# The last chunk of a language-model tower: whole gate blocks, output sums and what follows by halves, the last gelu unit in two, four roundings on VectorE

**Profile.** The page is one execution under the profiler, slowest core; times in us unless marked ns, Lnnn a source line. Parts: engine busy times, 40 slices in busy tenths (PEclk is TensorE's granted clock), DMA queues, the critical chain, the costliest instruction groups (busy, mean ns, idle before and its releaser), DMA issues. The chain is left out here.

```text
span 498.8 us, 7298 instructions
## 1 busy us (share of the span) xinstructions
PE 471.2 (94%) x2456; PEld 397.3 (80%) x2456; DVE 386.5 (77%) x640; ACT 311.0 (62%) x492; POOL 130.3 (26%) x155
## 2 busy tenths in 40 slices
PE   7867999799999999999999999999999999899994
PEld 5544778578898889888898889888988888699993
DVE  5366567858988797879886989779887978768596
ACT  2375454499348954597439934894479644943880
POOL 1062150231522072206021332205220612000042
PEclk9887999899999999999999999999999999989999
DMA  7600000000001000100001000100010001000002
GB/s 231 245 1 1 1 1 0 0 2 1 1 1 43 1 1 1 43 0 0 0 6 37 0 0 0 42 0 0 0 42 0 0 0 42 0 1 2 1 0 84
DMA packets 7860, 10.35 MB, mean 21 GB/s; under 512 B 735, under 2 KB 6946, under 8 KB 7842
## 3 DMA queue, kind: packets, MB, share of 16 engines
q1 hardware_dynamic: 7842, 10.12, 6.1%
HBM read 5.93 MB, written 4.19 MB: 20 GB/s over the span
## 5 line engine op out<-in xcount | busy, mean ns | idle before, releaser
L543 PE MATMUL bank<-wout,sw 128*128 128x256 f32 x336 | 74.8, 379 | 0.0
L543 PEld LDWEIGHTS bank<-wout,sw 128*128 128x128 f32 x336 | 63.2, 190 | 8.9 <-issue 0.5
L527 PE MATMUL bank<-xt_a_hi,wgu_hi 128*128 128x512 f32 x168 | 69.6, 414 | 0.4 <-ACT arena L932 0.4
L527 PE MATMUL bank<-xt_a_lo,wgu_hi 128*128 128x512 f32 x168 | 65.5, 390 | 0.0
L527 PE MATMUL bank<-xt_a_hi,wgu_lo 128*128 128x512 f32 x168 | 65.5, 390 | 0.0
L1122 DVE TENSOR_TENSOR arena<-arena 128x1024 f32<-128x1024 f32 x29 | 36.5, 1259 | 22.3 <-ACT arena L808 22.3
L554 PE MATMUL bank<-wf_hi,ffn 128*128 128x256 f32 x192 | 46.2, 282 | 0.0
L554 PE MATMUL bank<-wf_lo,ffn 128*128 128x256 f32 x192 | 45.6, 279 | 0.0
L527 PE MATMUL bank<-xt_b_hi,wf_hi 128*128 128x512 f32 x112 | 44.9, 401 | 0.0
L527 PE MATMUL bank<-xt_b_lo,wf_hi 128*128 128x512 f32 x112 | 44.2, 395 | 0.0
L527 PE MATMUL bank<-xt_b_hi,wf_lo 128*128 128x512 f32 x112 | 44.2, 395 | 0.0
(11 more groups left out here) (167 smaller groups left out, 1097.2 us busy)
## 6 DMA issues: line engine op xcount, KB each, us to landing
out<-arena SPq DMA_DIRECT2D x7, 512.0 KB, 2.9
arena<-w_gu SPq DMA_DIRECT2D x1, 1536.0 KB, 8.4
arena<-f_w SPq DMA_DIRECT2D x1, 1024.0 KB, 12.2
st_w<-f_w SPq DMA_DIRECT2D x1, 1024.0 KB, 14.1
arena<-w_gvd SPq DMA_DIRECT2D x1, 768.0 KB, 4.8
arena<-w_out SPq DMA_DIRECT2D x1, 768.0 KB, 10.1
out<-arena SPq DMA_DIRECT2D x2, 256.0 KB, 2.1
arena<-ids SPq DMA_DIRECT2D x2, 128.0 KB, 3.4
```

Source lines behind the costliest of these rows:

```text
L527: mm = pe.matmul(dst, lhs, rhs, start=n == 0, stop=n == len(terms) - 1)
L543: mm = pe.matmul(dst, sw[:, a, rows_], wout[0][:, f, :], start=f == 0 and t % 2 == 0, stop=f == FS - 1 and t % 2 == 1, skip_group_check=True)
```

**Old kernel.**

- measured, median of 3: 500.31 us
- the profiled execution's own time: 500.58 us
- its span in the profile: 498.8 us
- PE busy (TensorE matmul): 471.2 us, 94%
- DVE busy (VectorE): 386.5 us, 77%
- ACT busy (ScalarE): 311.0 us, 62%
- POOL busy (GpSimd): 130.3 us, 26%
- granted TensorE clock, mean: 0.979

**Computes.**

```python
# attention-like block, its second half
xn = _rmsnorm(x, rms_ffn_w)
gate = jax.nn.silu(jnp.einsum('bsd,fd->bsf', xn, W_gate))      # F = 768
up = jnp.einsum('bsd,fd->bsf', xn, W_up)
x = x + jnp.einsum('bsf,df->bsd', gate * up, W_out)
...
# feed-forward, ff_dim = 1024
h = jnp.einsum('bsd,df->bsf', x, w1) + b1
h = float2fix(h, MANT_BITS)                 # round to 1/256
h = pwlin_gelu_basic(h, MANT_BITS, MANT_BITS)   # 33 breakpoints on [-4, 4]
h = float2fix(h, MANT_BITS)
out = jnp.einsum('bsf,fd->bsd', h, w2) + b2
return float2fix(out, MANT_BITS)
...
h = _L0_tok_ref(x, ...)
h = h + _L0_attn_ref(_layernorm(h, axis=-1), ...)
h = h + _L0_ffn_ref(_layernorm(h, axis=-1), ...)
```

**Change tried.** Gate and up products, tanh and swiglu of the last chunk run on whole blocks of 512 tokens (six steps instead of twelve), with the previous chunk's gelu steps placed between them as in the loop. Two of the six gated blocks are kept in x3, since the buffer sw holds four. The output sums are still made by halves, and so is all behind them. The first down product of the previous chunk is ahead of the f1 products, its second between the two halves. Of the first half's eight roundings to int16, four (the odd blocks) are on VectorE. The last of the four gelu units is handled as two of 512 columns, of which ScalarE makes both final roundings.

```diff
+        UNIT = (0, 0, 4), (1, 0, 4), (2, 0, 4), (3, 0, 2), (3, 2, 4)
...
+        def last_sw(f):
+            return sw[:, f] if f < RA else x3[:, f - RA]
+
+        def unit(buf, u):
+            q, lo, hi = UNIT[u]
+            return buf[:, lo * CH // 2:hi * CH // 2]
...
-            def half_gate_up(n):
-                half, f = divmod(n, FS)
-                for e in range(2):
-                    if n < 2:
-                        bank_free(pe, NCH, NCH, 2 * n + e)
-                    else:
-                        wait(pe, sw_rdy if e else sg_rdy, LAST, n - 1)
-                    m = e * FS + f
-                    half_product(mmb[(2 * n + e) % 4], wgu, slice(m * P, (m + 1) * P), xta, half).then_inc(gu_mm[0], 1)
-
-            def half_out(n):
-                half, f = divmod(n, FS)
-                wait(pe, sw_rdy, LAST, n + 1)
+            def half_out(half, f):
+                wait(pe, sw_rdy, LAST, f + 1)
                 for t in range(2):
-                    mm = pe.matmul(rowb[half][:, t * D:(t + 1) * D], sw8[:, n % 8, t * P:(t + 1) * P], wout[0][:, f, :],
+                    at = (2 * half + t) * P
+                    mm = pe.matmul(rowb[half][:, t * D:(t + 1) * D], last_sw(f)[:, at:at + P], wout[0][:, f, :],
                                    start=f == 0 and t == 0, stop=f == FS - 1 and t == 1, skip_group_check=True)
                 mm.then_inc(out_mm[0], 1)
 
@@ -687,18 +684,15 @@
                         mm = pe.transpose(trb[k][:, t * P:(t + 1) * P], xn[:, t, k * P:(k + 1) * P], ident[:])
                     mm.then_inc(t4_mm[0], 1)
 
-            def half_f1(half):
-                wait(pe, t4_hi, LAST, (half + 1) * KD)
-                wait(pe, t4_lo, LAST, (half + 1) * KD)
-                for b in range(FF):
-                    if b < 4:
-                        if half == 0:
-                            wait(pe, sw_rdy if b % 2 else sg_rdy, LAST, NH - 1 + b // 2)
-                        else:
-                            wait(pe, num_rdy, LAST, b + 5)
-                    else:
-                        wait(pe, num_rdy, LAST, half * FF + b - 3)
-                    half_product(mmb[b % 4], wf1, slice(b * P, (b + 1) * P), xtb, half).then_inc(f1_mm[0], 1)
+            def half_f1(half, b):
+                if half == 0 and b < 4:
+                    wait(pe, sw_rdy if b % 2 else sg_rdy, LAST, FS - 1 + b // 2)
+                elif half == 0 or b < 4:
+                    n = b - 4 if half == 0 else b + 4
+                    wait(pe, num_v if n % 2 else num_rdy, LAST, n // 2 + 1)
+                else:
+                    wait(pe, num_rdy, LAST, FF // 2 + b - 3)
+                half_product(mmb[b % 4], wf1, slice(b * P, (b + 1) * P), xtb, half).then_inc(f1_mm[0], 1)
...
@@ -713,7 +707,7 @@
 
                 wait(pe, h3_rdy, LAST, half + 1)
                 for b in range(FF):
-                    wait(pe, ffn_rdy, LAST, half * 2 + b // 4 + 1)
+                    wait(pe, ffn_rdy, LAST, half * 2 + b // 4 + 1 if half == 0 or b < 6 else len(UNIT))
                     for t in range(2):
                         for e in range(2):
                             at = b * CH // 2 + t * P
@@ -725,34 +719,35 @@
             def tail():
                 wait(pe, t3_hi, LAST, KD)
                 wait(pe, t3_lo, LAST, KD)
-                for n in range(4):
-                    half_gate_up(n)
-                wait(pe, h3_rdy, PREV, 2)
-                half_out(0)
-                half_out(1)
-                half_gate_up(4)
-                half_gate_up(5)
-                half_out(2)
-                half_out(3)
-                half_gate_up(6)
-                half_gate_up(7)
-                half_out(4)
-                half_out(5)
-                for n in range(8, NH):
-                    half_gate_up(n)
-                for n in range(6, 10):
-                    half_out(n)
+                for f in range(FS):
+                    gate_up(NCH, NCH, f)
+                    if f == 2:
+                        wait(pe, h3_rdy, PREV, 2)
+                    if f in (3, 5):
+                        half_out(0, f - 3)
+                        half_out(0, f - 2)
+                half_out(0, 4)
+                half_out(0, 5)
+                for f in range(FS):
+                    half_out(1, f)
                 half_to_columns(0)
-                half_out(10)
-                half_out(11)
-                half_f1(0)
-                half_to_columns(1)
                 wait(pe, ffn_rdy, PREV, FP)
                 wait(pe, h3_rdy, LAST, 1)
                 previous_down(0)
-                half_f1(1)
-                for t in range(1, NT):
-                    previous_down(t)
+                wait(pe, t4_hi, LAST, KD)
+                wait(pe, t4_lo, LAST, KD)
+                for b in range(6):
+                    half_f1(0, b)
+                half_to_columns(1)
+                for b in range(6, FF):
+                    half_f1(0, b)
+                previous_down(1)
+                wait(pe, t4_hi, LAST, 2 * KD)
+                wait(pe, t4_lo, LAST, 2 * KD)
+                for b in range(FF):
+                    half_f1(1, b)
+                previous_down(2)
+                previous_down(3)
                 last_down(0)
                 last_down(1)
 
...
@@ -962,70 +946,75 @@
                 nc.scalar.activation(num2[:, q, at:at + CH // 2], mmb[b % 4][:, 0:CH // 2], ACT.Identity,
                                      bias=f1_b[:, b:b + 1]).then_inc(num_rdy[0], 1)
 
-            def half_segments(q):
-
-                wait(act, num_rdy, LAST, 4 * q + 4)
+            def unit_segments(u):
+
+                q = UNIT[u][0]
+                if q < 2:
+                    wait(act, num_rdy, LAST, 2 * q + 2)
+                    wait(act, num_v, LAST, 2 * q + 2)
+                else:
+                    wait(act, num_rdy, LAST, FF // 2 + 4 * (q - 2) + UNIT[u][2])
                 wait(act, grid_rdy, LAST, q - RM + 1)
-                nc.scalar.activation(seg[:, q % RM], num2[:, q], ACT.Identity, scale=1.0 / SEG,
+                nc.scalar.activation(unit(seg[:, q % RM], u), unit(num2[:, q], u), ACT.Identity, scale=1.0 / SEG,
                                      bias=floor_t[:]).then_inc(seg_rdy[0], 1)
 
-            def half_values(q):
-
-                wait(act, interp_rdy, LAST, q + 1)
-                wait(act, ffn_rdy, LAST, q)
-                nc.scalar.activation(last_x[q // 2][:, q % 2 * 2 * CH:(q % 2 + 1) * 2 * CH], grid[:, q % RG, 0].bitcast(I32),
-                                     ACT.Copy, scale=1.0 / QUANT).then_inc(ffn_rdy[0], 1)
+            def unit_grid(u, e):
+
+                q = UNIT[u][0]
+                g = unit(grid[:, q % RG, e], u)
+                if e == 0:
+                    wait(act, seg_rdy, LAST, u + 1)
+                    wait(act, ffn_rdy, LAST, q - RG + 1)
+                    nc.scalar.activation(g, unit(seg[:, q % RM], u), ACT.Gelu, scale=SEG / QUANT)
+                else:
+                    nc.scalar.activation(g, unit(seg[:, q % RM], u), ACT.Gelu, scale=SEG / QUANT,
+                                         bias=quarter[:]).then_inc(grid_rdy[0], 1)
+
+            def unit_values(u):
+
+                q = UNIT[u][0]
+                wait(act, interp_rdy, LAST, u + 1)
+                wait(act, ffn_rdy, LAST, u)
+                nc.scalar.activation(unit(last_x[q // 2][:, q % 2 * 2 * CH:(q % 2 + 1) * 2 * CH], u),
+                                     unit(grid[:, q % RG, 0], u).bitcast(I32), ACT.Copy, scale=1.0 / QUANT).then_inc(ffn_rdy[0], 1)
 
             def tail():
-                for n in range(NH):
-                    wait(act, gu_mm, LAST, 2 * n + 1)
-                    wait(act, sw_rdy, LAST, n - 1)
-                    nc.scalar.activation(th[:, n % 2, 0:CH // 2], mmb[2 * n % 4][:, 0:CH // 2], ACT.Tanh,
-                                         scale=0.5).then_inc(th_rdy[0], 1)
-                    if n == 0:
-                        ffn_values(PREV, 0)
-                    elif n == 1:
-                        segments(PREV, 2)
-                    elif n in (2, 3):
-                        grid_value(PREV, 2, n - 2)
-                    elif n == 4:
-                        segments(PREV, 3)
-                    elif n == 5:
-                        ffn_values(PREV, 1)
-                    elif n in (6, 7):
-                        grid_value(PREV, 3, n - 6)
-                    elif n == 9:
-                        ffn_values(PREV, 2)
+                for f in range(FS):
+                    wait(act, gu_mm, LAST, 2 * f + 1)
+                    wait(act, sw_rdy, LAST, f - 1)
+                    nc.scalar.activation(th[:, f % 2], mmb[2 * f % 4][:], ACT.Tanh, scale=0.5).then_inc(th_rdy[0], 1)
+                    for q, step in GRID[f]:
+                        (segments, grid_values, ffn_values)[step](PREV, q)
+                ffn_values(PREV, FP - 1)
                 half_hi(0)
```

(138 more changed lines are left out.)

**After the run.** Change in run time: -1.0%.

The changed kernel takes 495.66 us (median; 494.81 to 497.39), the kernel before beside it 501.16 us (499.59 to 502.34): a ratio of 0.990 with an interval of 0.985 to 0.994, so 3.0 to 7.4 us less.

The account below looks back on a forecast made before the run. TensorE was taken to bound the gate part, then VectorE, almost without a gap from the last chunk's first interpolation on. The terms -3.3 + 0.5 - 1.3 were summed to -4.1 us, so 496.2 us, range 493.8 to 498.9.

Parts of the forecast that it names:

- the banks are full after eight half products: Last chunk's gate part: half products fill four banks after eight instead of four whole ones; TensorE then stands 2.09 us.
- f1 products near 462: Last chunk, behind the gate part: the first f1 product starts near 462 us instead of 463.72.
- 3.5 us gone: Gate part on TensorE: whole blocks remove most of the 2.09 us pause plus 1.76 us of slower matmuls.
- 1 us of waiting for output sums: Against the gain: output sums wait for the last swiglu, behind the previous chunk's interpolation steps, about 1 us (estimate).
- 1.9 us of a down product: Against the gain: the previous chunk's first down product goes ahead of the first f1 product, about 1.9 us.
- First difference near 469, 3.3 us earlier: Last chunk on VectorE: the first gelu unit's interpolation starts near 469 us instead of 472.26, 3.3 us gained.
- half of the roundings on VectorE: Half of the first eight roundings use VectorE's 2.25 us idle; with fewer ahead of the first gelu unit, interpolation starts earlier.
- ScalarE's queue gives back 0.5 us: Behind the first interpolation: ScalarE's segments, gelus and roundings are nearly as long as VectorE's sequence; about 0.5 us lost.
- The end, 1.3 us: Kernel's end: half-unit last rounding, a quarter of the last down product behind it; 1.5 us less 0.2 for extra instructions.
- The way to the slower side: Second-half f1 products wait behind gelus, TensorE's clock drops, VectorE waits; two 3 us episodes give 502 us. Slower: chance 0.06.

**Why the prediction was right, and where its terms were off.**

The forecast was 496.2 us, 4.1 us less than before; measured were 495.66 us and a ratio of 0.990 (0.985 to 0.994). Counted from the last chunk's first gate product to VectorE's last instruction, the profiled tail became 3.4 us shorter (64.8 to 61.4 us). The rest of the difference in whole times lies within their spread: the code ahead of the tail is the same, and the tail's start alone varied between 429.5 and 431.9 us over eight profiles.

**Main cause of the gain.** The last chunk's gate part in whole blocks: with it alone the kernel took 498.47 us against 500.77 (ratio 0.9952, 0.9935 to 0.9969), and its profiled tail ended 1.7 us earlier, half of the whole gain. It removes what the forecast said it would. Before, TensorE had no free bank for 2.09 us and ran at a granted clock of 0.80 in the 8 us that followed, that is, for some 3 us at 1.2 instead of 2.4 GHz; with whole blocks neither is there. With nine useless matmuls in that pause of the old kernel the clock stayed at 1.00 and the kernel was faster, 498.78 against 500.77 us (ratio 0.9950 to 0.9986), with the f1 products 0.95 us earlier and the end of its profiled tail 0.8 us earlier. So about half of the 1.85 us by which those products came forward is the clock. The other half goes with the rest of the part, the pause itself and the fewer matmuls, less the down product of the previous chunk that now goes first; these weren't taken apart.
The Trainium skill says in "TensorE: Matmul & The Clock Gate", in its part on the clock gate, that the throttled clock is the default and activity releases it. The traces of the gate part agree: 0.80 behind the pause, 1.00 with dummy matmuls in it. The end of the kernel shows less of a rule: pauses of 2.7 us ahead of the last down product were followed by 0.66 and 0.76 in two profiles and by 1.00 in two others.

**One picture was wrong.** The forecast said that the banks are full after eight half products. They are full after four, since a half product takes a bank as a whole one does; that is why the pause came so early (24 half matmuls, 3.1 us of work). The 2.09 us were read from the trace, so the sum didn't suffer.

**f1 products near 462.** They started at 461.80 us (before 463.48), but the terms named do not add up to that: 3.5 us gone, against 1 us of waiting for output sums and 1.9 us of a down product, leave 0.6 us. What the forecast left out are the fewer, wider matmuls: 24 whole ones took 5.65 us where 48 half ones took 5.90, so all 72 save about 0.75 us (an estimate from these two). And TensorE stood only twice on that way, 0.28 us at an output sum and 0.29 us ahead of the f1 products, instead of the 1 us. That 462 was hit is in part luck.

**First difference near 469, 3.3 us earlier.** It started at 469.33 us (before 472.26), 3.1 us earlier when counted from the first gate product. But the reason given, half of the roundings on VectorE, was not it. With all eight back on ScalarE the first difference stayed where it was, 37.6 us after the first gate product against 37.7. With ScalarE's old order in addition, roundings 4 to 7 ahead of and between the two gelus of the first unit, it fell back to 38.9. The new order on ScalarE is what moved it. The f1 products come 0.68 us apart and a rounding on ScalarE takes 0.47, so ScalarE kept up with the first four by itself.

**ScalarE's queue gives back 0.5 us.** It gave back nothing: from the first difference to the last value VectorE has no idle time. That is where the four roundings on VectorE count. Back on ScalarE they made VectorE wait 0.67 us for the second unit's gelu, and the last value ended 0.6 us later.

**The end, 1.3 us.** This is what splitting the last gelu unit in two was to give: 1.5 us at the end less 0.2 for extra instructions. The term was mis-sized. The stretch from the last value to the last instruction went from 4.76 to 3.97 us, 0.8 instead of 1.5, and the four extra instructions cost VectorE 0.45 us instead of 0.2; the split is worth about 0.3 us in this profile (0.25 from the first difference on, against the run with the unit whole). What was left out is the clock of the last products. Behind VectorE's work on the third gelu unit there is a second line of work, GpSimd's rounding (2.8 us) and then all 32 matmuls of the last down product of the second half. Ahead of it TensorE stood 2.72 us, and the granted clock was 0.66 behind that, so the 32 matmuls took 5.30 us and ended last. In two profiles in which the clock was at 1.00 there, one with dummy matmuls in that pause and one without any but with the roundings back on ScalarE, the stretch took 3.39 and 3.35 us. That is 1.4 less than before, near the 1.5 of the forecast, and ScalarE's rounding was again what the last matmuls waited for, by 0.5 us. So with the clock up the split is worth about 0.9 us (4.75 us for the stretch with the unit whole, 3.39, less 0.45), with the clock down 0.3 (4.75, 3.97, less 0.45), the stretch with the unit whole having been measured with the clock up in both sums.

**The way to the slower side**, ScalarE's order making f1 products wait and TensorE slow down in the middle: TensorE stayed at 1.00 through 460 to 480 us, with the second half's transposition between the sixth and seventh f1 product and a down product between the halves. A pause of 2.1 us with a granted clock of 0.66 behind it, at 470 to 475 us, did appear where the gate part was taken alone, with nothing between the first half's f1 products and the second half's but that transposition; VectorE was at work on earlier units then and waited only 0.16 us.

By the end of the last value, differences between profiles give: gate part 1.7 us less (60.0 to 58.3 with it alone), ScalarE's order 0.54 less, the roundings 0.64 less, and 0.28 more between the gate part alone and the changed kernel with ScalarE's order and roundings as of old, which holds the split and TensorE's new order together and wasn't taken apart. That makes 2.6 us (60.0 to 57.4). Behind the last value it is 0.8 us, together 3.4. By the forecast's own terms: 3.3 was 3.1, the 0.5 given back was 0, and the end's 1.3 was 0.3. The second error made up for half of the third, by luck.

**What to carry to other kernels.**

Splitting work into halves does not halve the buffers it takes: where each half still occupies a whole bank, the producer of the halves is out of free banks sooner, and here TensorE paid twice, 2.09 us for the pause and up to 1.76 us for the clock behind it. When the last piece of a serial tail is cut in two, look for the second longest line of work to the same end, and for what a lower clock would make of it; here GpSimd's rounding with the matmuls behind it came within 0.5 us of the end with the clock up and took over with the clock down. In a strict queue, putting first what opens the next stage was worth about as much (0.54 us at the last value) as moving work to another engine (0.64), and both together were needed for VectorE to start early and then to have no gap.

**What the runs showed of the hardware.**

Pauses of the same length were followed by different clocks. Ahead of the last down product TensorE stood 2.72 us in the changed kernel (granted clock 0.66 in the 5 us from 485), 2.73 us with the roundings back on ScalarE (1.00), 2.73 us with the last unit whole (1.00 in 485 to 490 us), 2.73 us with ScalarE's old order (0.76), and 1.99 us in the old kernel with its first pause filled (0.67); in the old kernel as it was, 1.98 us at the same place were followed by 1.00. One profile that shows no drop is no proof that there is none in the next execution. The same windows with the roundings back, time, PE busy and granted clock:

```profile
485.00:490.00 5.00, 2.84 (x24) 1.00 0.31 105
490.00:493.00 3.00, 1.30 (x10) 1.00 0.26 86
```

In the changed kernel a VectorE difference, with two inputs from on-chip memory, took 2.06 instead of 1.22 us when it started about 0.1 us after a GpSimd instruction had, and 1.22 us when it started 1.4 us after one that was still running. Changed kernel, VectorE:

```profile
474.65 1.22 DVE L1344 TENSOR_TENSOR arena<-arena 128x1024 f32<-128x1024 f32 x1
...
478.64 2.06 DVE L1344 TENSOR_TENSOR arena<-arena 128x1024 f32<-128x1024 f32 x1
```

and its GpSimd:

```profile
473.25 2.78 POOL L455 TENSOR_SCALAR wgu_hi<-arena 128x1024 fp32r<-128x1024 int32 x1 [11.06 <-DVE arena L1350]
478.54 2.81 POOL L455 TENSOR_SCALAR wgu_hi<-arena 128x1024 fp32r<-128x1024 int32 x1 [2.51 <-DVE arena L1350]
```

The Trainium skill states in "GPSIMD Engine Reference", "Key points", that the two engines share their interfaces to on-chip memory and that VectorE instructions with two inputs there contend. This case's traces agree only in part: the 0.84 us were lost once, by the instruction that started beside GpSimd's, and not in the overlap as such. No run moved the GpSimd instruction, so that it is the cause is not shown. The profile of before has such a difference of 2.06 us too, so it plays no part in the gain.
